# A decoder layer with routed experts: order of loads, clips and bias matmuls, a share column in the sorted rows, and another last pass

### What does this kernel compute?

```python
# x: (16, 128, 256) float32, ctx: (16, 128, 256), mask: (16, 128)
# "self-attention": for one position, over its 16 heads of 16 columns
q, k, v = (rope(x @ wq.T), rope(x @ wk.T), x @ wv.T)    # heads split
w = softmax(einsum("bshd,bstd->bsht", q, k) / 4)
x = layernorm(x + einsum("bsht,bstd->bshd", w, v).reshape(b, s, 256) @ wo.T)

# cross-attention over the 128 context rows, 16 heads, with biases
p = clip(qx @ kx.T / 4, -50, 50); p = where(mask > 0.5, p, -50)
c = softmax(p) @ vx
delta = layernorm(rscale * (c @ Wo.T + bo)) * gamma + beta
x = layernorm(x + delta)

# experts: the two best of 8, shares from a softmax over the two scores
s = x @ router;  shares, idx = top2(softmax(s));  shares /= shares.sum()
y = sum_k shares[k] * (silu(x @ gate[idx_k]) * (x @ up[idx_k])) @ down[idx_k]
x = layernorm(x + y)
```

### Which lines change?

The weights of the attentions, the first x and the first context are issued before the first step. Expert weights and the spare blocks of xs (eight instead of seven) are loaded in eight pieces, one in each of eight steps from j = 2. In a step, x is loaded behind the heads, TensorE and ScalarE take the transposition of ctxn before the queries, and VectorE clips the first two groups of scores of the next tile at the end of the step, before it writes x2. The cross bias was a rounded part and a remainder, each added by an fp32r matmul with an identity; now 64 rows hold the rounded part and 64 the remainder, and one fp32r matmul with weights of 1/64 adds both. Each row's share is computed in its step and carried in a second extra column of xs, and a slot's result is multiplied by it on its way out of PSUM. A fetch waits for y of the slot six before, in place of its transposition and its row numbers. The results of a row's two experts lie side by side in yd. In the last pass TensorE adds x2 and the two results in PSUM with identity weights, VectorE takes the statistics from there, and ScalarE normalises and issues the stores.

The diff, cut to its core; declarations and waits that only take another semaphore's name are left out:

```diff
-SPARE = E - 1
+SPARE = E
 NB = 6
-DW = D + 1
+NF = 4
+DW = D + 2
...
-        bo_hi = sb("bo_hi", [P, D], F32R)
-        bo_lo = sb("bo_lo", [P, D], F32R)
+        bo_two = sb("bo_two", [P, D], F32R)
...
+            sp.dma_start(wo_sb[:], wo).then_inc(l_attw, 16)
             for dst, src in ((bq_sb, bq), (bk_sb, bk), (bv_sb, bv), (mask_sb, mask)):
                 sp.dma_start(dst[:], src).then_inc(l_cross, 16)
+            sp.dma_start(x_in[:], x[0]).then_inc(x_loaded, 16)
+            for dst, src in ((wk2_sb, wk2), (wv2_sb, wv2)):
+                sp.dma_start(dst[:], src).then_inc(l_attw, 16)
+            sp.dma_start(ctxT_in[:], ctxT[0]).then_inc(ctxT_loaded, 16)
+            for dst, src in ((wq2_sb, wq2), (wo2_sb, wo2)):
+                sp.dma_start(dst[:], src).then_inc(l_attw, 16)
 
...
-                if tB is not None and exists(tB + 1):
-                    sp.wait_ge(r1_done, tB + 1)
-                    sp.dma_start(x_in[:], one(x, tB + 1).rearrange("o p d -> (o p) d")).then_inc(x_loaded, 16)
                 if tO is not None:
...
                                      ).then_inc(k_loaded, 16)
+                if tB is not None and exists(tB + 1):
+                    sp.wait_ge(r1_done, tB + 1)
+                    sp.dma_start(x_in[:], one(x, tB + 1).rearrange("o p d -> (o p) d")).then_inc(x_loaded, 16)
                 if tQ is not None:
...
+            def expert_weights(e):
+                sp.dma_start(wgu_sb[:, :, bass.ds(e, 1)], wgu[:, :, bass.ds(e, 1)]).then_inc(l_experts, 16)
+                sp.dma_start(wd_sb[:, bass.ds(e, 1)], wd[:, bass.ds(e, 1)]).then_inc(l_experts, 16)
+                sp.dma_start(one(xs, E * REGION + e).rearrange("n p d -> p n d"), blank[:, bass.ds(E + e, 1)]
+                             ).then_inc(spare_kept, 16)
+
             step(*tiles(-4))
-            for dst, src in ((wo_sb, wo), (wk2_sb, wk2), (wv2_sb, wv2), (wq2_sb, wq2), (wo2_sb, wo2)):
-                sp.dma_start(dst[:], src).then_inc(l_attw, 16)
-            sp.dma_start(x_in[:], x[0]).then_inc(x_loaded, 16)
-            sp.dma_start(ctxT_in[:], ctxT[0]).then_inc(ctxT_loaded, 16)
             for dst, src in ((bo_sb, bo), (gam_sb, gamma), (bet_sb, beta), (rs_in, rscale)):
                 sp.dma_start(dst[:], src.partition_broadcast(P)).then_inc(l_bias, 16)
             sp.dma_start(rt_sb[:], router).then_inc(l_router, 16)
             sp.wait_ge(c_masks, 2 + NJ)
             sp.wait_ge(c_vones, 1)
             step(*tiles(-3))
-            step(*tiles(-2))
+            for j in range(-2, FIRST):
+                step(*tiles(j))
             sp.wait_ge(c_spare, 1)
-            sp.dma_start(xs[E * REGION:].rearrange("n p d -> p n d"),
-                         blank[:, E:]).then_inc(spare_kept, 16)
-            sp.dma_start(wgu_sb[:], wgu).then_inc(l_experts, 16)
-            sp.dma_start(wd_sb[:], wd).then_inc(l_experts, 16)
-            for j in range(-1, FIRST):
+            with sp.Fori(FIRST, FIRST + E) as j:
+                step(j + 4, j + 3, j + 2, j + 1, j, j - 1)
+                expert_weights(j - FIRST)
+            for j in range(FIRST + E, B + 1):
                 step(*tiles(j))
-            with sp.Fori(FIRST, LAST - 1) as j:
-                step(j + 4, j + 3, j + 2, j + 1, j, j - 1)
-            for j in range(LAST - 1, B + 1):
-                step(*tiles(j))
-
-            sp.wait_ge(n_rest, 1)
+
+            sp.wait_ge(n_step, 1)
...
                 if s >= NB:
                     sp.wait_ge(xgT_done, s - NB + 1)
-                    sp.wait_ge(to_done, s - NB + 1)
+                    sp.wait_ge(y_out, s - NB + 1)
                 sp.dma_start(xg[b][:], one(xs, where(s)).rearrange("o p d -> (o p) d")).then_inc(xg_loaded[b], 16)
...
-            pair = yd[0:TOP * B].rearrange("(k t) p d -> t p k d", k=TOP)
-            for t in range(B + NB // 2):
-                if t < B:
-                    if t >= NB:
-                        sp.wait_ge(ln3_step, 5 * (t - NB) + 2)
-                    sp.dma_start(yy[t % NB][:], pair[t]).then_inc(xg_loaded[t % NB], 16)
-                if t >= NB // 2:
-                    u = t - NB // 2
-                    sp.wait_ge(o_done, u + 1)
-                    sp.dma_start(out[u], o_sb[u % NB][:]).then_inc(stored[u % NB], 16)
+            pair = yd[0:TOP * B].rearrange("(t a) (q k) d -> t (a q) k d", a=TOP, k=TOP)
+            for t in range(B):
+                if t >= NB:
+                    sp.wait_ge(sum_done, t - NB + 1)
+                sp.dma_start(yy[t % NB][:], pair[t]).then_inc(xg_loaded[t % NB], 16)
...
-                if tB is not None:
-                    pe.wait_ge(x1T_out, tB + 1)
-                    pe.wait_ge(r1_done, tB + 1)
-                    for m in range(KC):
-                        for c in range(KC):
-                            ins = nc.tensor.matmul(W[:, P * m:P * m + P], wq2_sb[:, c, P * m:P * m + P],
-                                                   x1T[:, c], start=(c == 0), stop=(c == KC - 1))
-                    ins.then_inc(q2_done, 1)
...
                         ins = nc.tensor.transpose(T[:, P * c:P * c + P], ctxn[:, P * c:P * c + P], ident[:])
                     ins.then_inc(ctxnT_done, 1)
+                if tB is not None:
+                    pe.wait_ge(x1T_out, tB + 1)
+                    pe.wait_ge(r1_done, tB + 1)
+                    for m in range(KC):
+                        for c in range(KC):
+                            ins = nc.tensor.matmul(W[:, P * m:P * m + P], wq2_sb[:, c, P * m:P * m + P],
+                                                   x1T[:, c], start=(c == 0), stop=(c == KC - 1))
+                    ins.then_inc(q2_done, 1)
...
-                    nc.tensor.matmul(X[:, 0:D], ident_r[:], bo_hi[:], start=False, stop=False)
-                    nc.tensor.matmul(X[:, 0:D], ident_r[:], bo_lo[:], start=False, stop=True).then_inc(wo2_done, 1)
+                    nc.tensor.matmul(X[:, 0:D], halves_r[:], bo_two[:], start=False, stop=True
+                                     ).then_inc(wo2_done, 1)
...
+            pe.wait_ge(y_out, SLOTS)
+            pe.wait_ge(x2_kept, 16 * B)
+            for t in range(B):
+                b, n = t % NF, t % NB
+                pe.wait_ge(xg_loaded[n], 16 * (len(range(n, SLOTS, NB)) + t // NB) + 16)
+                if t >= NF:
+                    pe.wait_ge(o_done, t - NF + 1)
+                nc.tensor.matmul(sum_banks[b][:, 0:D], ident[:], x2_all[:, t], start=True, stop=False)
+                for k in range(TOP):
+                    ins = nc.tensor.matmul(sum_banks[b][:, 0:D], ident[:], yy[n][:, k], start=False,
+                                           stop=(k == TOP - 1))
+                ins.then_inc(sum_done, 1)
...
+                if tE is not None:
+                    act.wait_ge(gap_done, tE + 1)
+                    if after(tE, 1):
+                        act.wait_ge(w_done, tE)
+                    nc.scalar.activation(second[:], gap[:], ACT.Exp).then_inc(second_done, 1)
...
+                if tD is not None:
+                    act.wait_ge(ctxnT_done, tD + 1)
+                    if after(tD, 1):
+                        act.wait_ge(wo2_done, tD)
+                    copy(flat(ctxnT[:]), T[:, 0:D]).then_inc(ctxnT_out, 1)
...
-                if tD is not None:
-                    act.wait_ge(ctxnT_done, tD + 1)
-                    if after(tD, 1):
-                        act.wait_ge(wo2_done, tD)
-                    copy(flat(ctxnT[:]), T[:, 0:D]).then_inc(ctxnT_out, 1)
...
+            copy(halves_r[:], halves[:]).then_inc(c_idents, 1)
...
-            copy(bo_hi[:], bo_all[:]).then_inc(c_bohi, 1)
+            copy(bo_two[:], bo_all[:]).then_inc(c_bohi, 1)
...
-            act.wait_ge(gap_done, B)
-            nc.scalar.activation(second[:], gap_all[:], ACT.Exp).then_inc(second_done, 1)
...
+            for t in range(B):
+                b, n = t % 2, t % NB
+                act.wait_ge(off_done, t + 1)
+                if t >= NB:
+                    act.wait_ge(stored[n], 16 * (t // NB))
+                nc.scalar.activation(o_sb[n][:], sum_banks[t % NF][:, 0:D], ACT.Identity, scale=rstd3[b][:],
+                                     bias=off3[b][:]).then_inc(o_done, 1)
+                act.wait_ge(o_done, t + 1)
+                act.dma_start(out[t], o_sb[n][:]).then_inc(stored[n], 16)
...
+            pool.memset(halves[:], 2.0 / P).then_inc(c_fill, 1)
...
-            pool.iota(x2_id, pattern=[[B * P, TOP], [0, 1]], base=-P, channel_multiplier=1).then_inc(c_ids, 1)
-            pool.iota(id_step[:], pattern=[[0, TOP], [0, 1]], base=P, channel_multiplier=0).then_inc(c_ids, 1)
+            pool.iota(x2_id, pattern=[[1, TOP], [0, 1]], base=-TOP * P, channel_multiplier=TOP).then_inc(c_ids, 1)
+            pool.iota(id_step[:], pattern=[[0, TOP], [0, 1]], base=TOP * P, channel_multiplier=0).then_inc(c_ids, 1)
...
-                    nc.gpsimd.tensor_tensor(x2_id, x2_id, id_step[:], ALU.add).then_inc(id_done, 1)
```

(158 more changed lines are left out.)

11 lines of the change are left out of this document (3 added, 8 removed).

### Where does the old version spend its time?

One profiled execution on the slowest core, in us unless ns is written; L12 is line 12 of the kernel. 1 busy time (PEld: TensorE's weight loads), 2 busy tenths in 40 slices (PEclk: granted clock), 3 DMA queues, 4 the chain that ended last, 5 costly groups with the idle time before them and its releaser, 6 DMA issues.

```text
span 474.3 us, 11072 instructions
## 1 busy us (share of the span) xinstructions
PE 334.3 (70%) x3287; PEld 260.9 (55%) x3287; DVE 248.0 (52%) x838; ACT 183.9 (39%) x458; POOL 128.8 (27%) x188
## 2 busy tenths in 40 slices
PE   4368197997988988988988987775516999990000
PEld 3356075765766766766765764643305888870000
DVE  5024054574575575575575575444421656563994
ACT  2032245544545545545545554333102555540000
POOL 6001001223223223223223223213210565562231
PEclk9778679999999999999999999879556999996555
DMA  2949825536436436436435534301053555533662
GB/s 89 229 86 290 182 73 100 96 97 131 82 101 129 82 101 136 77 98 135 84 93 133 93 80 86 68 11 35 33 111 90 155 167 159 163 109 122 182 188 73
DMA packets 144527, 53.95 MB, mean 114 GB/s; under 512 B 106896, under 2 KB 141072, under 8 KB 144240
## 3 DMA queue, kind: packets, MB, share of 16 engines
q1 hardware_dynamic: 129760, 37.43, 35.4%
q0 software_dynamic: 3408, 9.33, 5.8%
q10 hardware_dynamic: 11328, 6.82, 4.7%
HBM read 29.66 MB, written 21.78 MB: 108 GB/s over the span
## 4 chain that ended last, share of the span: by engine, by line
PE 33%; DVE 20%; issue 18%; DMA 9%; POOL 8%; SPq 5%; ACT 3%; DVEq 1%; POOLq 1%; ACTq 0%
DMA q_heads<-dqk 5%; PE U L662 4%; PE W L662 4%; PE W L457 3%; PE S L680 3%; PE K L480 3%; DVE ex L942 3%; POOL xs L890 3%; PE U L417 3%; PE K L483 2%; POOL rstd L872 2%; POOL rstdx L872 2%; ACT q_par L770 2%; DVE s_max L951 2%; SPq L311 2%
## 5 line engine op out<-in xcount | busy, mean ns | idle before, releaser
L872 POOL TENSOR_TENSOR rstd<-ve,neg_half 128x1 f32<-128x1 f32 x48 | 28.2, 588 | 174.9 <-DVE ve L978 142.5
L890 POOL DMA_INDIRECT xs<-x_pair,place x32 | 32.2, 1006 | 76.3 <-DVE place L1026 71.4
L922 POOL DMA_INDIRECT yd<-yg,to x39 | 37.4, 959 | 42.6 <-DVE to L1155 41.3
L424 PE MATMUL K<-xT_in,wqkv_sb 128*128 128x128 f32 x256 | 40.0, 304 | 8.4 <-DMA wqkv_sb<-wqkv_dram 6.1
L424 PEld LDWEIGHTS K<-xT_in,wqkv_sb 128*128 128x128 f32 x256 | 35.0, 210 | 14.0 <-issue 11.0
L417 PE MATMUL U<-ex,v 128*17 128x128 f32 x512 | 25.7, 288 | 22.9 <-DVE ex L942 22.9
L437 PE MATMUL Y<-k_blk,q_pairs 128*32 128x128 f32 x512 | 33.5, 414 | 7.8 <-ACT vs L700 7.0
L1031 DVE BATCH_NORM_STATS2 stx<-X 128x6 f32<-128x256 f32 x16 | 6.9, 432 | 59.7 <-PE X L573 59.7
L571 PE MATMUL X<-wo_sb,ctxnT 128*128 128x256 f32 x64 | 20.0, 439 | 17.1 <-ACT ctxnT L700 17.1
L417 PEld LDWEIGHTS U<-ex,v 128*17 128x17 f32 x512 | 9.6, 97 | 39.4 <-issue 30.1
L942 DVE TENSOR_SCALAR ex<-ex,ex_top 128x512 f32<-128x512 f32 x64 | 29.0, 479 | 3.4 <-issue 1.7
(11 more groups left out here) (181 smaller groups left out, 845.0 us busy)
## 6 DMA issues: line engine op xcount, KB each, us to landing
xg<-xs SPq DMA_DIRECT2D x39, 128.5 KB, 2.2
dqk<-qks ACTq DMA_DIRECT2D x16, 256.0 KB, 2.3
yy<-yd SPq DMA_DIRECT2D x16, 256.0 KB, 2.9
xT_in<-xT_dram SPq DMA_DIRECT2D x16, 128.0 KB, 2.1
dv<-vs ACTq DMA_DIRECT2D x16, 128.0 KB, 3.0
x_in<-x_dram SPq DMA_DIRECT2D x16, 128.0 KB, 2.1
ctxT_in<-ctxT_dram SPq DMA_DIRECT2D x16, 128.0 KB
q_heads<-dqk SPq DMA_DIRECT2D x64, 32.0 KB, 2.0
```

The costliest lines, as they stand in the source:

```text
L424: ins = nc.tensor.matmul(K[:, P * m:P * m + P], wqkv_sb[:, c, P * m:P * m + P], xT_in[:, c], start=(c == 0), stop=(c == KC - 1))
L872: return nc.gpsimd.tensor_tensor(o, i, neg_half[:], ALU.pow)
L890: nc.gpsimd.indirect_dma_start(out=xs.rearrange("n p d -> (n p) d"), out_offset=bass.IndirectOffsetOnAxis(ap=place[:, k:k + 1], axis=0), i ...
L922: nc.gpsimd.indirect_dma_start(out=yd.rearrange("n p d -> (n p) d"), out_offset=bass.IndirectOffsetOnAxis(ap=to[b][:], axis=0), in_=yg[b][ ...
```

### How fast was the old version?

| what | value |
|---|---|
| median of 3 runs | 475.29 us (475.0 to 480.08) |
| profiled execution, its own time | 476.17 us |
| span of the profile | 474.3 us |
| busy: PE, PEld | 334.3 us (70%), 260.9 us (55%) |
| busy: DVE, ACT, POOL | 248.0 us (52%), 183.9 us (39%), 128.8 us (27%) |
| chain that ended last, by engine | PE 33%, DVE 20%, issue 18%, DMA 9%, POOL 8%, SPq 5%, ACT 3% |
| q_heads<-dqk on that chain | 5% of the span |
| 0 to 70 us | PE busy 39.08 us, clock 0.78, DMA share 0.64 |
| 150 to 231 us | PE busy 71.51 us of 81, clock 1.00, DMA share 0.45 |
| 370 to 432 us (slots) | PE busy 56.60 us of 62, clock 0.98, DMA share 0.49 |
| 432 to 474.3 us (last pass) | PE busy 0, DVE busy 31.81 us, POOL 10.65 us, DMA share 0.51 |

### What happened to the run time?

Change in run time: -7.9%.

| what | before | after |
|---|---|---|
| median of the comparison | 477.69 us (475.0 to 480.84) | 440.08 us (439.58 to 440.14) |
| ratio, 95% interval | | 0.921 (0.914 to 0.928) |
| profiled execution, its span | 476.17, 474.3 us | 440.13, 438.3 us |
| busy PE, DVE, POOL | 334.3, 248.0, 128.8 us | 354.1, 232.0, 145.9 us |
| first x2, last x2 | 81.5, 341.9 us | 66.6, 301.7 us |

The sum did not come about as forecast, and five stretches show it. They are cut at the events of the table's last two rows: the start, 15 steps from x2 to x2, the end of the steps, the slots, the last pass. Here are the steps, the slots and the last pass, first the windows of the kernel before, then of the kernel after: bounds, length, busy us of PE, PEld, DVE, ACT and POOL (instructions), granted clock, DMA share, GB/s.

A forecast was written before the change was run, and what follows sets the result against it. No single engine was taken to bound the whole kernel; the change acts at three places with different limits. From 475.3 us, -13 (start), -12 (steps), -9 (last pass) and +4 (charges) gave 445 us, range 431 to 458.

The forecast's parts named there:

- small charges: Steps and slots: 2 us for the share column's GpSimd operations and 2 us for fetches that wait for y.
- Start: Before the first step: spreading some 4 MB of loads returns 10 us, issuing attention weights and first tiles early about 3 us.
- Steps: Steps of about 17.6 us, chain through VectorE: moved clips gain 12 us over about 14 steps; share column costs 2 us.
- Clips: In each step, behind x2: two VectorE clips, 0.88 us, leave the chain when moved into the wait for GpSimd's power.
- The one bias matmul: In each step, at the cross output: dropping the other bias matmul is worth little, since GpSimd's two scatters release the normalisation.
- Share column: In each step: three small GpSimd operations just ahead of the two scatters, charged 2 us in all.
- Slots: Experts' slots: a fetch of rows waits for y of six slots before instead of its transposition, charged 2 us.
- the forecast's way to end slower: 505 us: start and steps give 25 us, fetches stall 39 slots by 0.8 us, last pass 8 us more, weights delay eight steps.
- Last pass: Last pass: TensorE adds with three float32 matmuls a tile, taking 25 us in place of 34, a gain of 9 us.

### Why the total was right and two of its terms were not

The kernel went from 477.7 to 440.1 us (ratio 0.921, 0.914 to 0.928); forecast were 445 us, from 475.3, as a sum of -13 for the start, -12 for the steps, -9 for the last pass and +4 for small charges. The main cause of the gain is the shorter step: 25.3 us over the 15 steps from the first x2 to the last, and the largest part of that is that ctxn, the cross-attention's result ahead of its output projection, is now transposed ahead of the queries (0.90 of 1.66 us a step). The earlier start gives 14.9 us and the last pass 9.3 us; the slots of the experts give 14.8 us back. That the total came out is luck: two errors of opposite sign, some 15 us in the steps and 13 us in the slots, nearly cancelled.

- **Start, forecast -13, measured -14.9.** The forecast took the heads of step -1 to stand behind 4 MB of expert weights in one queue. With these loaded at once again, and all else as changed, the heads took 13.73 us and the kernel 451.7 us, 11.6 us more. Loaded in pieces, they cost the steps nothing that shows: 235.1 us with the pieces, 235.2 without. The other 3 us were put down to earlier attention weights; they are what remains, and were not tried alone. Nor does a run separate the place in the queue from the sharing of the DMA engines. The Trainium skill, "DMA: Bandwidth & Descriptors", section "Queues, rings and completion order", states that on each DMA engine a ring's descriptors are taken in the order of the ring; the 13.73 us, against at most 3.3 us for any transfer of heads in the changed kernel, agrees with it.

- **Steps, forecast -12 + 2, measured -25.3.** Here a step of the prediction failed: that the earlier ctxn was worth little "since GpSimd's two scatters, not the cross output, release the normalisation". In the kernel before, GpSimd had ended its second scatter and then waited on for the variance of the cross output, 1.5 us in the chain; that piece was marked "issue", without a releaser, and so was read as a cost of the scatters. Its releaser stood in the timeline: vex, that variance on VectorE, which waited for a matmul that stood 0.78 us for ScalarE's copy of ctxn. With the order of ctxn and the queries put back alone, the step grew from 15.95 to 16.85 us and the kernel to 455.2 us, 15.1 us more. This order, for which nothing was counted, is the largest single part of the step's gain. Some of the wait is left: in a steady step of the changed kernel GpSimd's power (the normalisation's inverse root) still starts 0.53 us behind the scatter, for want of vex, where in a later step it starts 0.03 us behind it (270.15 us, after a scatter of 269.16 us and 0.96).

- **Clips, forecast 0.88 us a step, measured 0.61.** The forecast took two clips of VectorE off the chain behind x2. The mechanism held, and the clips' own cost too: from x2 to TensorE's matmul behind the next clip 2.53 us became 1.64. What it missed is that GpSimd's power now runs beside the clips and takes 0.82 us instead of 0.56, which gives 0.26 us back. With the clips put back alone the step grew by 0.61 us and the kernel took 446.5 us, 6.4 us more.

- **The one bias matmul, forecast little.** Issued twice, the kernel took 439.9 us (436.95 to 443.39), no difference; in the trace 0.12 us of a step. With the clips, the order and the matmul all put back, the step was 17.60 us again (17.61 before) and the kernel took 464.4 us.

- **Share column, charged 2 us.** Each row's share is computed in its step by three small operations on GpSimd ahead of the scatters. In a steady step they end at 139.63 us and the row numbers for the scatter at 140.43 us, so they are not on the chain there; only in the last three steps does the scatter wait for them, and there they end at most 0.2 us behind the row numbers.

- **Slots, charged 2 us, measured +14.8.** A fetch into one of six buffers had waited for the transposition of the slot that held the buffer; now it waits for that slot's y, since the share is read there from the buffer. The charge had no rows behind it; the forecast's way to end slower had 0.8 us for each of the 39 slots, and it was 0.38 us. The way round holds, besides the slot itself, 0.8 to 1.1 us from the end of y to the start of the transfer and 2.2 to 3.2 us for the transfer. In the changed kernel the waits for fetches come to 13.8 us on TensorE's weight loads and 7.2 us on its matmuls; before there were none in the slots. With the share copied out of the buffer and the fetch released as before, the slots took 70.7 us, as before the change, and the kernel 425.1 us, 15.0 us less. The Trainium skill, "Perfetto Trace Analysis", section "Identifying Performance Opportunities", says that one gap repeating on the engine that should be saturated can mean too little SBUF or PSUM for the next tile (it names buffer count and tile sizes); the repeated waits for fetches agree, and here it was the time at which a buffer comes free that was altered, not their number.

- **Last pass, forecast -9, measured -9.3.** VectorE had paced it at 2.13 us a tile; now TensorE adds. The sums take 2.9 us for the first tile and 1.30 us from the third on, as two matmuls of that size in the kernel before had shown after an idle stretch (1.71 us) and later (0.87 us). No run put the last pass back alone.

### What carries over to other kernels?

A piece of a chain that names no releaser is an open question, not a cost of the operation in front of it: look in the timeline for what the next instruction waits for, since the fix may be an order of two operations on another engine. When a buffer is read once more, later, its refill moves to that read; count the whole way round, with the issue and the slowest transfer, and copy the one late column out if it doesn't fit. And a total that comes out near the forecast says little about its terms: here cutting both traces at the same events showed two misses, of some 15 and 13 us.

### What did the hardware show that was not expected?

GpSimd's power on 128 values took 0.56 us alone and, in a steady step, 0.82 us beside VectorE's two clips of 128x512, and it ended with them (147.15 against 147.12 us). With the clips moved away it took 0.56 us again. The Trainium skill, "SBUF — State Buffer", section "SBUF: two separate sides", states that GpSimd and some modes of VectorE take one pair of ports in turn, the first to start holding it for its whole instruction. The longer power agrees with that; that the clips run in such a mode no run here shows.
